# A four-block network: the input's chain first, keys and mask earlier, q and k copied together, a new step order

### What does this kernel compute?

```python
def L0_attn(x, gamma, w_qkv, w_out, pm_k, pm_v):      # 16 heads of 64, windows of 64, 16 memory keys
    q, k, v = split(rmsnorm(x, gamma, 1e-6) @ w_qkv)
    k, v = concat(pm_k, k), concat(pm_v, v)           # in each window
    sim = q @ k.T * 64 ** -0.5                        # masked: causal in the window, memory seen by all
    return softmax(sim) @ v @ w_out
def L0_ffn(x, w_gate, w_up, w_down):                  # all operands quantised to FP4 in blocks of 16
    return fp4_linear(silu(fp4_linear(x, w_gate)) * fp4_linear(x, w_up), w_down)
def L1_attn(x, emb, qkv_w, o_w):                      # full attention over 256 tokens
    scores = q @ k.T * 64 ** -0.5 + emb[relative_buckets]
    return softmax(scores) @ v @ o_w.T
def L1_ffn(x, ...):                                   # 16 experts, 8 chosen, and a shared one
    return sum(combine[e] * expert(x, e)) + shared(x)
x = layernorm(x + L0_attn(x, ...))
x = layernorm(x + L0_ffn(x, ...))
x = layernorm(x + L1_attn(x, ...))
x = layernorm(x + L1_ffn(x, ...))
```

### What does the change do?

The input's squares and scaling (rms, scale, with turn0 at place 4) stand ahead of the first weights in the plan. The transfers of the memory keys, the mask and the small identity are issued ahead of v's weights. q and k share one tensor and leave PSUM in one instruction; the factor 1/8 moves into the exponential (first layer), into the fused add (second layer), and its inverse into the bias line. A first-layer q or k product of sequence 0 waits for the high weights, and only its third product for the low ones. The loop ahead of the plan makes five products instead of six, and nearly all places in the table differ; the diff shows those of the first part.

```diff
...
-        "rms": (1, 9),
-        "scale": (2, 11),
-        "mem": (12, 33),
-        "turn0": (5, 19),
-        "w0": (0, 3, 4, 7, 13, 18, 22, 38),
-        "qk0": (14, 15, 16, 17, 32, 34, 35, 39, 43, 46, 47, 52, 72, 79, 92, 98),
-        "v0": (21, 23, 59, 62, 74, 89, 110, 135),
-        "S0": (20, 29, 42, 51, 64, 80, 108, 115),
-        "E0": (27, 37, 44, 54, 75, 84, 111, 126),
-        "wq": (28, 31, 48, 50, 55, 58, 61, 63, 71, 85),
-        "warm": (6, 8, 10, 24, 112, 134, 149, 170),
-        "line": (30,),
-        "load1": (25, 36, 45, 76, 176, 186),
-        "w1": (56, 69, 153, 161, 199, 251),
...
+        "rms": (0, 27),
+        "scale": (1, 32),
+        "mem": (3, 28),
+        "turn0": (4, 40),
+        "w0": (2, 5, 8, 10, 13, 14, 22, 30),
+        "qk0": (9, 11, 12, 15, 31, 33, 35, 36, 47, 56, 57, 61, 74, 89, 90, 95),
+        "v0": (23, 24, 46, 64, 73, 112, 136, 137),
+        "S0": (21, 29, 43, 51, 69, 83, 109, 118),
+        "E0": (18, 34, 42, 58, 82, 104, 113, 130),
+        "wq": (39, 48, 50, 53, 54, 60, 62, 65, 68, 75),
+        "warm": (6, 7, 16, 17, 19, 25, 178, 320),
+        "line": (41,),
+        "load1": (20, 80, 92, 120, 134, 144),
+        "w1": (70, 125, 164, 197, 198, 199),
...
 GROUP = 4
 BANKS = 5
-WARMING = 6
+WARMING = 5
 WARMS = 8
...
         w_out = sb("w_out", [P, INNER])
         x_in = sb("x_in", [P, TOKENS])
         xT_hi, xT_lo = sb("xT_hi", [P, TOKENS], F32R), sb("xT_lo", [P, TOKENS], F32R)
-        qT = sb("qT", [P, 2, PAIRS, TOKENS])
-        kT = sb("kT", [P, 2, PAIRS, SEQS * SEQ_KEYS0])
+        WIN_QK, SEQ_QK = WIN + KEYS0, SEQ + SEQ_KEYS0
+        qkT = sb("qkT", [P, 2, PAIRS, SEQS * SEQ_QK])
         v1 = sb("v1", [P, TILES, 2, HALF * HD])
         e = sb("e", [P, BUFFERS, 2 * CHUNK])
         pT = sb("pT", [P, BUFFERS, 2 * CHUNK])
...
         def w0_done(c, piece=1):
             return w0_ready["d"].after(("w0", c, piece)) if c in FIRST_CHUNKS else w0_ready["p"].after(("w0", c, None))
+        def w0_high(c, piece=1):
+            return w_hi_ready.after(("w0", c, piece if c in FIRST_CHUNKS else None))
+
         def wait_emptied(engine, step):
             for who in emptied_by(step):
                 engine.wait_ge(*bank_read[who].after(step))
...
             ts = norm_tiles(step)
             return slice(ts[0] * P, (ts[-1] + 1) * P)
-        def k_parts(kind, s, half, pair, bank):
-
-            k0, src = s * SEQ_KEYS0, bank[:, SEQ:2 * SEQ]
+        def qk_parts(kind, s, half, pair, bank):
+
+            at, src = s * SEQ_QK, bank[:, 0:2 * SEQ]
             if kind == "qk1":
-                return kT[:, half, pair, k0:k0 + SEQ], src
-            to = kT[:, half, pair, k0:k0 + SEQ_KEYS0].rearrange("p (w k) -> p w k", k=KEYS0)[:, :, 0:WIN]
-            return to, src.rearrange("p (w k) -> p w k", k=WIN)
+                return qkT[:, half, pair, at:at + 2 * SEQ], src
+            windows = qkT[:, half, pair, at:at + SEQ_QK].rearrange("p (w k) -> p w k", k=WIN_QK)[:, :, 0:2 * WIN]
+            return windows.rearrange("p w (c k) -> p c w k", c=2), src.rearrange("p (c w k) -> p c w k", c=2, k=WIN)
         def mem_keys(half, pair):
-            return kT[:, half, pair, :].rearrange("p (w k) -> p w k", k=KEYS0)[:, :, WIN:KEYS0]
+            return qkT[:, half, pair, :].rearrange("p (w k) -> p w k", k=WIN_QK)[:, :, 2 * WIN:]
         def expert_w(n, m):
...
             return max(n for n in range(ALL) if (s, n) not in experts_direct)
         def comb_group(s, g):
-            tok = slice(s * SEQ, (s + 1) * SEQ)
             if g < EXPERTS // GROUP // 2:
                 return v1[:, s * QT + g, :, :].rearrange("p a (b q) -> p (a b) q", q=SEQ)
-            return qT[:, g - EXPERTS // GROUP // 2, :, tok]
+            return qkT[:, g - EXPERTS // GROUP // 2, :, s * SEQ_QK:s * SEQ_QK + SEQ]
         def comb_of(s, n):
             return comb_group(s, n // GROUP)[:, n % GROUP, :]
...
                 sp.dma_start(raw[:, columns(c, 0)], d["w_qkv_0"][:, source(c, 0)]).then_inc(w0_loaded[c, 0], 16)
             for c in FIRST_CHUNKS:
                 sp.dma_start(raw[:, columns(c, 1)], d["w_qkv_0"][:, source(c, 1)]).then_inc(w0_loaded[c, 1], 16)
+            sp.dma_start(mem_k[:, :], d["mem_k"]).then_inc(mem_k_loaded, 16)
+            sp.dma_start(mask[:, :], d["mask"]).then_inc(mask_loaded, 16)
+            sp.dma_start(ident16[:, :], d["ident16"]).then_inc(mask_loaded, 16)
             later_chunks = [chunk_of(part, half) for half in range(2) for part in range(3)][len(FIRST_CHUNKS):]
             sp.dma_start(raw[:, columns(later_chunks[0])], d["w_qkv_0"][:, source(later_chunks[0])])\
               .then_inc(w0_loaded[later_chunks[0], None], 16)
             sp.dma_start(ident_x[:, HEAD + SEQ:], d["ident_x"][:, HEAD + SEQ:]).then_inc(x_loaded[1], 16)
-            sp.dma_start(mem_k[:, :], d["mem_k"]).then_inc(mem_k_loaded, 16)
-            sp.dma_start(mask[:, :], d["mask"]).then_inc(mask_loaded, 16)
-            sp.dma_start(ident16[:, :], d["ident16"]).then_inc(mask_loaded, 16)
             for half in range(2):
                 for slot in range(2):
                     for w in range(2):
...
                     wait_emptied(pe, older)
                 return bank_of(step)
-            def project(out, a, b, a_cols, b_cols):
+            def project(out, a, b, a_cols, b_cols, low_parts=None):
                 (a_hi, a_lo), (b_hi, b_lo) = a, b
                 pe.matmul(out, a_hi[:, a_cols], b_hi[:, b_cols], start=True, stop=False)
                 pe.matmul(out, a_hi[:, a_cols], b_lo[:, b_cols], start=False, stop=False)
+                if low_parts:
+                    pe.wait_ge(*low_parts)
                 return pe.matmul(out, a_lo[:, a_cols], b_hi[:, b_cols], start=False, stop=True)
...
                     bank = start_bank(step)
                     wait_emptied(pe, (f"turn{kind[2]}", s))
                     for part in range(2):
+                        low_parts = None
                         if s == 0 and kind == "qk0" and pair % 2 == 0:
-                            pe.wait_ge(*w0_done(chunk_of(part, half), pair // 2))
+                            pe.wait_ge(*w0_high(chunk_of(part, half), pair // 2))
+                            low_parts = w0_done(chunk_of(part, half), pair // 2)
                         elif s == 0 and kind == "qk1" and pair == 0:
                             pe.wait_ge(*w1_ready.after(("w1", chunk_of(part, half))))
                         col = chunk_of(part, half) * CHUNK + pair * P
                         mm = project(bank[:, part * SEQ:(part + 1) * SEQ], (w_hi, w_lo), (xT_hi, xT_lo),
-                                     slice(col, col + P), slice(s * SEQ, (s + 1) * SEQ))
+                                     slice(col, col + P), slice(s * SEQ, (s + 1) * SEQ), low_parts)
                     mm.then_inc(bank_full.sem, 1)
                 elif kind == "v0" or kind == "v1":
                     t, half = at
...
                         for par in range(2):
                             r = slice(par * HD, (par + 1) * HD)
                             for w in range(2):
-                                q0, k0 = t * P + w * WIN, s * SEQ_KEYS0 + (2 * a + w) * KEYS0
+                                q0 = s * SEQ_QK + (2 * a + w) * WIN_QK
+                                k0 = q0 + WIN
                                 mm = pe.matmul(scores[w * WIN:(w + 1) * WIN, par, pair * KEYS0:(pair + 1) * KEYS0],
-                                               qT[r, half, pair, q0:q0 + WIN], kT[r, half, pair, k0:k0 + KEYS0],
+                                               qkT[r, half, pair, q0:q0 + WIN], qkT[r, half, pair, k0:k0 + KEYS0],
                                                start=False, stop=True, skip_group_check=True)
                     mm.then_inc(scores0_full.sem, 1)
                 elif kind == "warm":
...
                         pe.wait_ge(*shifted0.after(last_s0))
                     for qt in range(QT):
-                        q0, k0 = s * SEQ + qt * P, s * SEQ_KEYS0
+                        q0, k0 = s * SEQ_QK + qt * P, s * SEQ_QK + SEQ
                         for par in range(2):
                             r = slice(par * HD, (par + 1) * HD)
-                            mm = pe.matmul(scores[:, par, qt * SEQ:(qt + 1) * SEQ], qT[r, half, pair, q0:q0 + P],
-                                           kT[r, half, pair, k0:k0 + SEQ], start=True, stop=True)
+                            mm = pe.matmul(scores[:, par, qt * SEQ:(qt + 1) * SEQ], qkT[r, half, pair, q0:q0 + P],
+                                           qkT[r, half, pair, k0:k0 + SEQ], start=True, stop=True)
                             if qt + 1 == QT:
                                 mm.then_inc(scores1_full.sem, 1)
                 elif kind == "T1":
...
                         act.activation(x_in[:, cols], src, ACT.Copy)
                     act.activation(xT_hi[:, cols], src, ACT.Copy, scale=scale).then_inc(xT_hi_ready.sem, 1)
```

(44 more changed lines are left out.)

### What does the profiler show before the change?

How to read it: one execution, slowest core, us unless ns; L and a number is a source line. 1 busy time by engine, 2 the same in 40 slices (tenths; PEclk the granted TensorE clock), 3 DMA queues, 4 the chain that set the end, 5 groups by cost and what they waited for, 6 DMA issues and landing times.

```text
span 197.6 us, 5132 instructions; the slowest of 8 cores (196.6 to 197.6 us)
## 1 busy us (share of the span) xinstructions
PE 185.5 (94%) x1816; PEld 156.6 (79%) x1816; DVE 154.3 (78%) x477; ACT 138.2 (70%) x381; POOL 84.7 (43%) x110
## 2 busy tenths in 40 slices
PE   7799799999998989999999999999999999999991
PEld 6677698998767887677786877977677998999990
DVE  1557999979999589799997769878556788659864
ACT  3467668746785605899987689858998636665852
POOL 2175366994324532200030544733005573777940
PEclk9999999999999999999999999999999999999998
DMA  5899960041245139601263364352754000492001
GB/s 119 184 209 225 126 116 3 9 89 41 51 104 130 28 119 215 125 31 25 85 129 100 101 132 108 97 171 63 215 197 113 9 0 2 80 293 57 3 0 55
DMA packets 13497, 19.55 MB, mean 99 GB/s; under 512 B 1792, under 2 KB 10656, under 8 KB 13472
## 3 DMA queue, kind: packets, MB, share of 16 engines
q1 hardware_dynamic: 13472, 19.23, 40.5%
HBM read 18.37 MB, written 0.85 MB: 97 GB/s over the span
## 4 chain that ended last, share of the span: by engine, by line
PE 63%; DVE 18%; SPq 6%; ACT 4%; issue 3%; DMA 3%; POOL 0%; DVEq 0%; ACTq 0%
PE outs L865 7%; PE scores L822 7%; PE turned L838 6%; PE shared L765 6%; PE shared L632 4%; PE shared L633 3%; PE shared L634 3%; DMA ffn_wq<-in_w_down 3%; PE outs L749 2%; PE turned L933 2%; PE turned L932 2%; PE turned L934 2%; SPq L541 2%; PE outs L632 2%; PE outs L633 2%
## 5 line engine op out<-in xcount | busy, mean ns | idle before, releaser
L1048 ACT ACTIVATE e<-e,neg_max 128x256 f32<-128x256 f32 x64 | 31.6, 498 | 3.0 <-DVE neg_max L1193 3.0
L1430 POOL TENSOR_TENSOR h_lo<-pT,h_hi 128x256 fp32r<-128x256 f32 x31 | 22.5, 743 | 10.2 <-ACT h_hi L1098 9.9
L1193 DVE CUSTOM_DVE_ANT_0 e<-scores,bias 128x256 f32<-128x256 f32 x64 | 23.3, 420 | 3.6 <-PE scores L822 3.4
L632 PE MATMUL shared<-xT_hi,w_hi 128*128 128x256 f32 x64 | 20.2, 316 | 1.0 <-DVE xT_lo L1154 0.7
L1393 POOL TENSOR_TENSOR w_lo<-raw,w_hi 128x512 fp32r<-128x512 f32 x6 | 8.6, 1431 | 27.6 <-ACT w_hi L967 27.6
L822 PE MATMUL scores<-kT,qT 64*128 64x256 f32 x128 | 18.1, 401 | 0.6 <-DVE neg_max L1193 0.6
L633 PE MATMUL shared<-xT_lo,w_hi 128*128 128x256 f32 x64 | 18.0, 282 | 0.0
L634 PE MATMUL shared<-xT_hi,w_lo 128*128 128x256 f32 x64 | 18.0, 281 | 0.0
L1400 POOL TENSOR_TENSOR e<-e,inv_sum 128x320 f32<-128x320 f32 x16 | 13.4, 857 | 8.5 <-DVE inv_sum L1182 8.4
L838 PE MATMUL turned<-ident_x,e 128*128 128x128 f32 x128 | 16.8, 274 | 0.0
L1405 POOL TENSOR_TENSOR w_lo<-raw,w_hi 128x384 fp32r<-128x384 f32 x8 | 7.9, 1008 | 19.4 <-ACT w_hi L978 19.4
(11 more groups left out here) (224 smaller groups left out, 560.6 us busy)
## 6 DMA issues: line engine op xcount, KB each, us to landing
bias<-line_scratch SPq DMA_DIRECT2D x16, 192.0 KB, 3.9
raw<-in_w_qkv SPq DMA_DIRECT2D x10, 256.0 KB, 5.5
spread<-inverse_scratch SPq DMA_DIRECT2D x8, 256.0 KB, 3.9
v<-comb_scratch SPq DMA_DIRECT2D x4, 512.0 KB, 6.8
qT<-comb_scratch SPq DMA_DIRECT2D x4, 512.0 KB, 9.8
raw<-in_experts SPq DMA_DIRECT2D x3, 576.0 KB, 5.1
raw<-in_experts SPq DMA_DIRECT2D x2, 768.0 KB, 4.9
w_out<-in_w_out SPq DMA_DIRECT2D x2, 512.0 KB, 5.0
```

The lines of the kernel that those rows point to most:

```text
L632: pe.matmul(out, a_hi[:, a_cols], b_hi[:, b_cols], start=True, stop=False)
L1048: ins = act.activation(part, part, ACT.Exp, bias=neg_max[:, b, c:c + 1], scale=-1.0, accum_out=sums1[:, s, half, of:of + 1])
L1193: dve.tensor_tensor_reduce(e[:, b, c * SEQ:(c + 1) * SEQ], scores[:, par, qt * SEQ:(qt + 1) * SEQ], bias[:, half * HALF + 2 * pair + par, ...
L1430: pool.tensor_tensor(h_lo[:, g % RING, :], h[:, g % 3 * SEQ:(g % 3 + 1) * SEQ], h_hi[:, g % RING, :].bitcast(F32), ALU.subtract).then_inc( ...
```

### How fast was the old version?

| quantity | value |
|---|---|
| time, median of 3 runs | 200.1 us (200.07 to 200.38) |
| profiled execution, its own time | 199.46 us |
| its span on the slowest core | 197.6 us (others 196.6 to 197.4) |
| granted TensorE clock, mean of the slowest core | 0.996 |
| TensorE products busy | 185.5 us (94%) |
| VectorE busy | 154.3 us (78%) |
| ScalarE busy | 138.2 us (70%) |
| GpSimd busy | 84.7 us (43%) |

### What did the forecast say?

The prediction took TensorE as the bound, busy 185.5 of 197.6 us. Head 1.2, single copy 0.3 and warming steps 0.4 summed to 1.9 us off 200.1, giving 198.2 us, range 196.7 to 200.3.

### Did it help?

Run time stayed within half a per cent, down by 0.43%.

| | before | with the change |
|---|---|---|
| median | 200.84 us (20 executions, from 199.83) | 199.77 us (20 executions, from 199.49) |
| ratio | 1 | 0.9957 (95% interval 0.9938 to 0.9975) |
| beside other experiments, on another chip | 200.48 us | 199.75 us, ratio 0.9951 (0.9933 to 0.9969) |
| slowest core of an execution, median | 198.6 us (77 executions on three other chips) | 197.6 us (18 executions) |
| median core of an execution, median | 197.55 us | 197.12 us |

A forecast was written before the change was run, and what follows sets the result against it.

The forecast's parts named there:

- Step 1: At the head: the input's chain, begun at 3.4 us, ends near 7.1, which alone could bring 1.7 us.
- Step 2: Behind the head: of the 1.7 us won there, 1.2 us survive, as the next weights are bound by transfers.
- Step 3: Copies of q and k banks: one of 0.59 us replaces two taking 0.66; TensorE waits little for them, so 0.3 us.
- Step 4: From 55 to 75 us: three warming steps (12 products) leave, most from where TensorE would have waited for quantisation; 0.4 us.
- Step 5: All other changes of the order, anywhere in the kernel: counted as zero.
- The feared loss in VectorE's full stretch: From 45 to 60 us: added steps make scores and v wait, or granted clock falls; 200.9 us, chance of slower 0.12.

### Why was the prediction wrong?

The forecast was 198.2 us, 1.9 us less than before; the ratio of 0.9957 is 0.9 us.

**The main cause of what was measured** is that two larger effects work against each other. The new order makes the head shorter, and a later stretch, from the second attention to the last expert product, longer by 1.7 us.

The head: the first q product starts at 7.4 us instead of 8.4, and the second attention at 73.55 instead of 75.05, 1.5 us earlier (medians of the cores of one profiled execution each). The place of the input's chain carries much of it. With the input's squares and scaling put back behind the first weights, and its turning behind two more pieces of them, the kernel took 202.01 us (ratio to before 1.0055, 1.0036 to 1.0074) instead of 199.77 (0.9957). Its first product stood 1.4 us later, and its last expert product 1.6 us later.

The later stretch: it took 115.7 us on every core before and 117.45 with the change. It took 117.6 with the new order alone, on the kernel before with two copies, and 115.7 with only the input's chain moved. So the order makes it longer.

The profiled execution of before was one of its best (199.46 us), so the typical head gain is larger. An estimate: behind the last expert product every kernel takes about 6.05 us more. If the stretch is as long in executions without a profile, the median core (197.55 us before, 197.1 with the change) had a head gain of 2.1 us, and the slowest core (198.6 and 197.6) one of 2.7. Less the 1.7 us, that leaves the 0.4 and 1.0 us that were measured.

No part does this by itself: the chain alone on the old kernel brought nothing (1.0013, 0.9983 to 1.0044), nor did the new order without the single copy, the earlier keys and the waits for high weights (1.0005, 0.9979 to 1.0032). Which of these has to join the order was not tried one by one.

Why the slowest core also lags less (0.5 us behind the typical core instead of 1.05) is shown only for the worst cases. VectorE and ScalarE work in order, so in the old order a late weight holds up the input or the copies of the q and k banks. On one core of the kernel with one copy alone TensorE then idled for 1.98 us, on one core of the kernel with the chain alone for 2.09 us, and the granted clock fell to 0.50. A core with a mean clock below 0.993, as such a fall gives, was found 21 times in 616 before and 0 in 144 with the change. But these cases are a small part: of the 77 executions of before, 17 had one (mean 200.96 us), and the mean of all, 200.56 us, is only 0.1 above that of the other 60, 200.45 us. What makes the rest of the lag is open.

On the clock, the Trainium skill, "TensorE: Matmul & The Clock Gate", section "What's actually happening", says that the array is clocked at half rate after idling and at full rate when busy. The traces agree: 0.50 in the 2 us from 8 to 10 us behind the first hole and from 14 to 16 us behind the second, and 1.00 from 10 to 12 us, which the second hole fills.

**Step 1, the first product 1.7 us earlier, at 7.0 to 7.3: mechanism right, size wrong.** The cores had it at 7.0 to 7.8, median 7.4, but before they had had it at 8.0 to 9.0, median 8.4. I had read 8.94 on one of the two latest cores; the gain is 1.0 us in the profiled executions. The input also landed later than reckoned: 3.1 us after its issue instead of 2.6. The squares and the scaling alone are not enough: moved ahead of the first weights on the kernel before, they left the first product at 8.6 us. With the new order alone, where the turning too stands ahead of the second weights, it came at 7.7.

**Step 2, that 1.2 us of it survive because TensorE is full behind it: right.** The lead was 1.5 us at the second attention's first scores. And with the same order behind the head, a first product 1.4 us later gave a last expert product 1.6 us later, so a shift at the head arrives at the end.

**Step 3, one copy instead of two for 0.3 us: not borne out.** Alone it measured a ratio of 1.0023 (0.9996 to 1.0050). The copy takes 0.60 us, as read. What the forecast did not see is a loss behind it: on all eight cores TensorE waited 1.0 us instead of 0.3 for the second sequence's combination weights, and the stretch from the second attention took 116.3 us instead of 115.7. With one copy the chain of small VectorE steps ahead of these weights has a gap of 0.29 us without a releaser, and in the old tail its last step takes 0.5 us instead of 0.19. Whether the copy helps ahead of that is not clear from one execution (66.35 us from the first product to the second attention instead of 66.7, cores from 65.6 to 67.0). What it is worth inside the whole change no run isolates.

**Step 4, three warming steps leaving the stretch from 55 to 75 us for 0.4 us: partly misread.** Two of the three left it; a third left from just ahead of it, at 51 us. Both kernels have eight such steps (32 records): of the three, two moved to the head and one to 133 us, inside the second attention. No run isolates this term.

**Step 5, "the rest of the order I count as zero": this is the step that failed.** No reason was given for it, and the order costs 1.7 us behind the first scores of the second attention. 0.65 of it falls ahead of the last V product, where the warming step at 133 us now stands (four products, 0.5 us). 1.1 falls behind it. From the last output projection a chain of small steps (residual, norm, turning, gates, top 8, weights) takes 6.67 us before and 6.97 after, the 0.3 us being the gap of step 3. The change puts one expert more ahead of that projection and one less behind it, so TensorE has less to do during the chain. It waits 0.7 us at its end instead of 0.3. It also waits for the turning and for the gates, where it had not waited before; by the starts of its products that costs 0.3 us each. Putting only the old tail order back, with the rest of the change kept, did not return them: the last expert product stood at 191.1 again, because that chain then took 7.34 us, 0.3 us of it a last step held until GpSimd was done. On one chip the old tail took 199.85 us and the change 199.75.

**What the forecast left out:** the metric is the slowest of 8 cores over many executions, and I reckoned on the profile of one good execution. That the total came out on the forecast side is partly luck: a typical head gain larger than forecast met a loss that was not in the sum. The feared loss in VectorE's full stretch did not come: from 45 to 60 us the clock stayed at 1.00, and the lead still grew, from 1.2 us at the first window scores to 1.5.

### What carries over to other kernels?

In an engine's fixed order, put nothing that waits for a transfer ahead of work that TensorE needs and whose input is already there. Here a later input chain cost 1.4 us at the head, and 1.6 us of it arrived at the end. Price the rest of a new order too, and don't put it at zero: measure the time between two landmarks in both kernels, as it stays the same on all cores while the order is the same. Look in it for a chain of small dependent steps, and count the independent work that stands behind the step that starts it. Take the landmarks of all cores, not of the slowest, before sizing a gain at the head.

### What did the hardware show that I had not expected?

- A small VectorE instruction with two operands in SBUF (128 x 32) took 0.19 us by itself, and 0.51 and 0.76 us when it started early in a GpSimd subtraction of 0.72 us, ending 0.05 us after it. Started 0.13 us ahead of a subtraction's end it took 0.19 us. The Trainium skill, "GPSIMD Engine Reference", section "Specifications", says that GpSimd's SBUF interfaces are shared with VectorE, with contention for instructions that have two SBUF inputs; the traces agree. No run took GpSimd's step away.
- A gap of 0.29 us without a releaser stands in front of the same small VectorE instruction on all eight cores of every kernel with one copy for q and k, and on none of a kernel with two. 12 filler instructions earlier in the stream took it away. What makes it is open.
- A gap of 2.65 us without a releaser stood inside a block of small products on TensorE, behind a stretch (25 to 33 us) with the transfers 0.98 busy. Its cause wasn't tried.
